# W1 W2^T computed one row block at a time beside value tiles 13 to 20, with W1 turned wholly by DMA, x by DMA from tile 8, and the constant row loaded behind tiles 22 and 27

## The chip, the cores and the metric

The kernel runs on one Trainium2 chip, on eight NeuronCores. Every core takes one batch element (4096 rows of 1024 numbers) and all the weights, and no core needs another. The metric is the device time in microseconds (us) of the slowest core, the median over several executions. Engines are named as in the profile: PE (TensorE matmul), PEld (its weight loads), DVE (VectorE), ACT (ScalarE), POOL (GpSimd), SP (SyncE, which here only issues DMAs).

## The reference, cut to what matters

```python
xn = layernorm(x)                                  # x: (8, 4096, 1024)
Q = xn @ W1 + b1;  K = xn @ W2 + b2;  V = xn @ W3 + b3
attn = softmax(Q @ K.T / 32)
att = (attn @ V) @ W4 + b4
# W_real, W_imag (512 x 512) are sums of products of the small G1, G2 factors
real = xn_r @ W_real.T - xn_i @ W_imag.T + bias_real     # xn_r, xn_i: halves of xn
imag = xn_r @ W_imag.T + xn_i @ W_real.T + bias_imag
out = x + att + concat(real, imag)
```

## The kernel before, in words

The weights are folded. W34 = W3 W4 replaces the pair (W3, W4), so that "value tile" k is V[k] = xn[k] W34 for the 128 rows of tile k. A = W1 W2^T replaces (W1, W2): scores are xn A xn^T, with some bias terms. The program has three stretches.

1. **Start.** W3 is turned (transposed) and W34 is computed.
2. **Value tiles 0 to 30.** For each of them, PE runs 16 matmuls of 128x512 (`v_half`, L642, two halves of 8, into the accumulators `pf` and `po` in turn) and ACT moves the result to `V` (`evict_v`). The input of a tile comes down a chain over four engines: SP loads x of tile k+4 into one of four buffers (L216); DVE takes mean and variance (`stats`); ACT makes the reciprocal deviation (`ln_rstd`); DVE makes the shift (`shift`, L340); POOL writes the normalised bf16 tile into one of two buffers `xnn` (`ln_apply`, L289); then the tile is turned into `XT`. For k < NPE (12) PE turns it: `turn`, eight 128x128 transposes into a bank of `ring`, moved out by DVE or ACT in turn (`evict_group`, by the parity of `seq`). From k = NPE on, SP issues a DMA transpose (L214). DVE, ACT, PE, POOL and SP each have the steps k written out in program order, and all engines execute strictly in that order, waiting on semaphores.
   Between the value tiles PE also turns W2 (groups `w2` in steps 1 to 8) and row blocks 0 to 3 of W1 (groups `w1` in steps 9 to 12); row blocks 4 to 7 of W1 are turned by DMA (L223, two behind tile 13 and two behind tile 14). After value tile 15 (AFOLD = 16) PE stops the value tiles and does the weight stretch: the small columns `cc` (L747, L750), eight row blocks of A (L760, 16 matmuls each, into `pf`/`po`) and the row u (L768), while DVE does most of its 21 remaining weight operations (`weight_op`, the G1 x G2 products) and ACT moves the blocks to A. Then value tiles 16 to 30 follow.
   The buffer A first holds the raw W1 (POOL loads it in pairs of row blocks at steps 4, 6, 7, 9).
   Behind tile 31 SP loads b4 and the two bias halves, each spread over 128 partitions (L225 to L229); DVE adds them to the constant row `cb` (L432, L434), and ACT waits for the second sum (L546) before the first move of `g_group(0)`.
3. **Attention.** `g_group(0)` (L672, 64 matmuls over four banks of `ring`, moved to `GT` by ACT at L550) stands before value tile 30. For each of 32 row tiles: scores (L788), the complex layer (L801, L808, L815), values (L830), softmax on DVE and ACT; one more `g_group` for every four row tiles.

The profiled kernel's code, with its line numbers, follows.

Of the kernel before, what the change touches and what calls it, by code (L numbers as in the profile page):

```python
# [16 lines left out]
NT = T // 128  # L17
NTB = T // 512
NGRP = NT // 4
AFOLD = 16  # L20

NPE = 12


def build_nc():
# [61 lines left out]
    bias_in = GT[:, 0:4, :].rearrange("p a n -> p (a n)").bitcast(F32)  # L87
# [3 lines left out]
    W2T = V[:, 16:24, :]  # L91
# [55 lines left out]
    s_xtp, s_vmm, s_w2tp, s_w1tp = sem("xtp"), sem("vmm"), sem("w2tp"), sem("w1tp")  # L147
# [24 lines left out]
    d_w1t = sem("d_w1t")  # L172
# [17 lines left out]
    groups = ([("w3", m) for m in range(8)] + [("xn", 0), ("xn", 1)]  # L190
              + [g for k in range(AFOLD) for g in step_groups(k)])
# [12 lines left out]
    def sync_program(e):  # L204
# [6 lines left out]
        for k in range(NT):  # L211
            e.wait_ge(s_lnap, k + 1)
            if k >= NPE:
                e.dma_start_transpose(XT[:, :, rows(k)], xnn[k % 2]).then_inc(d_xt[k % 2], 16)  # L214
            if k + 4 < NT:
                e.dma_start(xg[k % 4], x_d[rows(k + 4), :]).then_inc(d_xg[k % 4], 16)  # L216
            if k in (13, 14):

                if k == 13:
                    e.wait_ge(s_w2tp, 8)  # L220
                e.wait_ge(d_w1[k - 11], 16)
                for m in (2 * k - 22, 2 * k - 21):
                    e.dma_start_transpose(W1T[:, :, rows(m)], W1raw[:, m, :]  # L223
                                          ).then_inc(d_w1t, 16)
        e.dma_start(b4_in, bass.AP(b4_d.tensor, 0, [[0, 128], [1, 1024]])).then_inc(d_bb, 16)  # L225
        e.wait_ge(s_wdv, 28)
        e.dma_start(bias_in[:, 0:512], bass.AP(br_d.tensor, 0, [[0, 128], [1, 512]])
                    ).then_inc(d_bb, 16)
        e.dma_start(bias_in[:, 512:1024], bass.AP(bi_d.tensor, 0, [[0, 128], [1, 512]])  # L229
                    ).then_inc(d_bb, 16)  # L230
# [30 lines left out]
    def gpsimd_program(e):  # L261
# [36 lines left out]
        for k in range(NT):  # L298
# [4 lines left out]
            elif k in (4, 6, 7, 9):  # L303
                if k == 4:
                    e.wait_ge(s_gtp, 4)
                n = (4, 6, 7, 9).index(k)
# [22 lines left out]
    def vector_program(e):  # L329
# [15 lines left out]
        def evict_group(g):  # L345
# [3 lines left out]
            e.wait_ge({"w3": s_w3tp, "xn": s_xtp, "w2": s_w2tp, "w1": s_w1tp}[kind], n + 1)  # L349
            dst = {"w3": W3T, "xn": XT, "w2": W2T, "w1": W1T}[kind]  # L350
            e.tensor_copy(dst[:, :, rows(n)], pt[0]).then_inc(s_pt[0], 1)

        def step(k):
            if k + 3 < NT:
                shift(k + 3)
            if k < AFOLD:
                for g in step_groups(k):
                    evict_group(g)
# [24 lines left out]
        def weight_ops(n0, n1):  # L383
            for n in range(n0, n1):
                weight_op(n)

# [17 lines left out]
        weight_ops(0, 7)  # L404
# [15 lines left out]
        for h in range(2):  # L420
            e.wait_ge(s_ubm, 2)
            e.tensor_copy(ub[:, 512 * h:512 * (h + 1)], bank[2 + h]).then_inc(s_ub, 1)
        weight_ops(12, 21)
        e.wait_ge(s_ub, 2)
        e.reduce_sum(su[:, :], ub[:, :], axis=AX.X).then_inc(s_su, 1)
        for k in range(AFOLD, NT):
            step(k)
            if k < AFOLD + 7:
                weight_op(21 + k - AFOLD)
        e.wait_ge(d_bb, 48)  # L430
        e.wait_ge(s_w34e, 6)
        e.tensor_add(cb[:, :], cb[:, :], b4_in).then_inc(s_cbe, 1)  # L432
        e.wait_ge(s_cbe, 1)
        e.tensor_add(cb[:, :], cb[:, :], bias_in).then_inc(s_cbe, 1)  # L434
# [77 lines left out]
    def scalar_program(e):  # L512
# [7 lines left out]
        def evict_group(g):  # L520
# [3 lines left out]
            e.wait_ge({"w3": s_w3tp, "xn": s_xtp, "w2": s_w2tp, "w1": s_w1tp}[kind], n + 1)  # L524
            dst = {"w3": W3T, "xn": XT, "w2": W2T, "w1": W1T}[kind]
# [6 lines left out]
        def step(k):  # L532
            if k >= 1 and k != AFOLD:
                evict_v(k - 1)
            if k < AFOLD:
                for g in step_groups(k):
                    evict_group(g)
# [3 lines left out]
        def evict_g(g):  # L541
            for c in range(8):
                e.wait_ge(s_gmm, 8 * g + c + 1)
                if c == 0:
                    if g == 0:
                        e.wait_ge(s_cbe, 2)  # L546
# [42 lines left out]
        for k in range(AFOLD):  # L589
            step(k)  # L590
        evict_v(AFOLD - 1)
        for n in range(8):
            e.wait_ge(s_am, n + 1)
            e.activation(A[:, n, :], big[(n + 1) % 2][:, :], AF.Identity).then_inc(s_ae, 1)
        for k in range(AFOLD, NT - 1):
# [27 lines left out]
    def tensor_program(e):  # L623
        def turn(g):
# [5 lines left out]
            else:  # L630
                d_w, raw, done = {"w3": (d_w3[n], W3raw, s_w3tp),
                                  "w2": (d_w2[n // 2], W2raw, s_w2tp),
                                  "w1": (d_w1[n // 2], W1raw, s_w1tp)}[kind]
# [8 lines left out]
        def v_half(k, h):  # L642
            if h == 0:
# [3 lines left out]
                elif k in (AFOLD, AFOLD + 1):  # L647
                    e.wait_ge(s_ae, k - AFOLD + 7)
# [9 lines left out]
        def g_group(g):  # L658
            for c in range(8):
# [4 lines left out]
                elif c == 0:  # L664
                    e.wait_ge(s_ae, 8)
                    for k in (0, 1):
                        e.wait_ge(s_pt[k], (len(groups) - 1 - k) // 2 + 1)
                    e.wait_ge(*turned(NT - 2))
                    e.wait_ge(*turned(NT - 1))
# [64 lines left out]
        for k in range(AFOLD):  # L734
            gs = step_groups(k)
            for g in gs:
                turn(g)
            v_half(k, 0)
            v_half(k, 1)


        e.wait_ge(d_w1t, 64)
        for b in range(2):
# [154 lines left out]
```

## Time and profile before

| | us |
|---|---|
| median of 3 executions | 1297.14 |
| fastest | 1293.47 |
| profiled execution, its own time | 1296.3 |
| span of its slowest core (6) | 1294.7 |
| span of its fastest core (2) | 1287.4 |

A span is the time from the first to the last instruction of a core. PE is busy in 1276.1 us of the span. The chain of work that ended last gives PE 97% of its time, and most of it is scores (34%) and values (33%) of the attention stretch. The value tiles of stretch 2 (L652) are 8% and the whole of stretch 2 ends some 220 us into the span. The rest of the document speaks of the first 220 us. "Lines" and "waits" of the profile group instructions; the timeline merges instructions of one line that follow each other (x2 is two of them).

### The profile page before, as it was taken

Reading aid. Unit: us, or ns where it says so; the run is one execution under the profiler, and the core shown is the slowest. Engines: PE = TensorE matmul, PEld = TensorE weight load, DVE = VectorE, ACT = ScalarE, POOL = GpSimd, SP = SyncE. Lnnn points to the kernel's source line nnn. Section 1 sums busy time; section 2 is a strip of 40 time slices with the busy share of each in tenths; the row PEclk is TensorE's granted clock in tenths of the full one; section 3 lists DMA queues with packets and bytes.
Section 4 is the critical chain, followed back from the end, with each engine's and each line's share of the span. In section 5 each row is a group of like instructions: output and inputs, shape, how many; then the busy total and the mean of one; then the engine's idle time right before and its main releaser. Section 6 shows DMA issues by size and latency. Waiting matters only on the chain.

```text
span 1294.7 us, 16471 instructions; the slowest of 8 cores (1287.4 to 1294.7 us)
## 1 busy us (share of the span) xinstructions
PE 1276.1 (99%) x6142; PEld 588.7 (45%) x6142; DVE 522.5 (40%) x860; ACT 329.4 (25%) x463; POOL 169.5 (13%) x123
## 2 busy tenths in 40 slices
PE   6999998999999999999999999999999999999998
PEld 3555443444444444444444444444444444444444
DVE  4455661444144424442344333333433244414442
ACT  2453332312321122222112321122222212221111
POOL 2232132111011111111111111111111011101110
PEclk8999999999999999999999999999999999999999
DMA  9879294122222213321223223220233122322222
GB/s 134 202 188 203 49 196 73 33 66 66 65 65 65 66 33 82 76 71 33 66 65 79 52 52 79 66 66 33 65 79 80 39 65 66 65 65 66 65 66 66
DMA packets 178846, 100.74 MB, mean 78 GB/s; under 512 B 160824, under 2 KB 162896, under 8 KB 178768
## 3 DMA queue, kind: packets, MB, share of 16 engines
q1 hardware_dynamic: 173152, 91.28, 29.5%
q0 software_dynamic: 5408, 8.39, 4.4%
q8 instruction: 50, 0.82, 0.3%
q14 instruction: 28, 0.23, 0.1%
q10 hardware_dynamic: 208, 0.02, 0.0%
HBM read 51.43 MB, written 16.78 MB: 53 GB/s over the span
## 4 chain that ended last, share of the span: by engine, by line
PE 97%; DMA 2%; issue 0%; DVE 0%; POOL 0%; SPq 0%; ACT 0%; POOLq 0%; DVEq 0%; ACTq 0%
PE ring L788 34%; PE po L830 33%; PE ring L672 8%; PE pf L652 4%; PE po L652 4%; PE pf L815 2%; PE pf L801 2%; PE pf L808 2%; PE po L709 1%; PE ring L639 1%; PE pf L760 1%; PE po L760 1%; PE pf L709 1%; DMA V<-W 1%; DMA GT<-bim 1%; PE po L861 1%
## 5 line engine op out<-in xcount | busy, mean ns | idle before, releaser
L788 PE MATMUL ring<-XT,GT 128*128 128x512 bf16 x2048 | 447.4, 379 | 0.2 <-ACT Et L611 0.2
L830 PE MATMUL po<-V,ET 128*128 128x512 bf16 x1984 | 438.3, 379 | 0.0
L788 PEld LDWEIGHTS ring<-XT,GT 128*128 128x128 bf16 x2048 | 200.3, 98 | 242.0 <-issue 0.6
L830 PEld LDWEIGHTS po<-V,ET 128*128 128x128 bf16 x1984 | 194.1, 98 | 234.1
L475 DVE TENSOR_REDUCE mx<-ring 128x1 f32<-128x512 f32 x256 | 176.8, 691 | 210.8 <-PE ring L788 210.6
L501 DVE SCALAR_TENSOR_TENSOR xr<-po,rrv,xr 128x1024 f32<-128x1024 f32 x31 | 39.8, 1284 | 419.8 <-PE po L830 419.8
L326 POOL TENSOR_TENSOR xr<-xr,cb 128x1024 f32<-128x1024 f32 x32 | 75.0, 2343 | 939.6 <-DVE junk L480 939.6
L606 ACT ACTIVATE S<-ring 128x512 f32<-128x512 f32 x128 | 76.4, 597 | 423.7 <-DVE mx L475 423.6
L611 ACT ACTIVATE Et<-ring,ngm 128x2048 bf16<-128x2048 f32 x32 | 63.0, 1968 | 300.4 <-DVE ngm L494 300.4
L672 PE MATMUL ring<-XT,A 128*128 128x512 bf16 x512 | 113.7, 383 | 3.3 <-ACT GT L550 3.3
L672 PEld LDWEIGHTS ring<-XT,A 128*128 128x128 bf16 x512 | 50.4, 99 | 65.2 <-issue 5.9
L550 ACT ACTIVATE GT<-ring,cc 128x512 bf16<-128x512 f32 x64 | 43.7, 688 | 87.5 <-PE ring L672 79.2
L616 ACT ACTIVATE Et<-S,ngm 128x2048 bf16<-128x2048 f32 x32 | 63.7, 1990 | 0.0
L652 PE MATMUL pf<-ET,XT 128*128 128x512 bf16 x256 | 57.9, 379 | 0.4 <-ACT ET L558 0.4
L652 PE MATMUL po<-ET,XT 128*128 128x512 bf16 x256 | 57.9, 379 | 0.0
L452 DVE TENSOR_TENSOR xr<-xr,pf 128x1024 f32<-128x1024 f32 x32 | 39.1, 1221 | 3.8 <-DVE xr L447 0.5
L480 DVE SCALAR_TENSOR_TENSOR junk<-xr,ub 128x1024 bf16<-128x1024 f32 x32 | 38.9, 1216 | 0.0
L323 POOL TENSOR_TENSOR XS<-XT 128x512 bf16<-128x512 bf16 x32 | 36.8, 1149 | 11.1 <-DVE cb L434 8.5
L652 PEld LDWEIGHTS pf<-ET,XT 128*128 128x128 bf16 x256 | 24.7, 98 | 29.1 <-issue 0.5
L652 PEld LDWEIGHTS po<-ET,XT 128*128 128x128 bf16 x256 | 24.8, 98 | 28.8
L490 DVE TENSOR_TENSOR mxr<-mxv,rrow 128x1 f32<-128x1 f32 x32 | 33.8, 1055 | 5.9 <-DVE mxv L487 5.9
L801 PE MATMUL pf<-Wf,XT 128*128 128x512 bf16 x128 | 32.9, 379 | 0.0
(104 smaller groups left out, 641.8 us busy)
## 6 DMA issues: line engine op xcount, KB each, us to landing
xr<-x SPq DMA_DIRECT2D x40, 512.0 KB, 3.3
out<-xr SPq DMA_DIRECT2D x31, 512.0 KB, 2.6
S<-x SPq DMA_DIRECT2D x16, 512.0 KB, 6.1
Et<-x SPq DMA_DIRECT2D x8, 512.0 KB, 5.8
V<-W POOLq DMA_DIRECT2D x2, 1024.0 KB, 16.6
V<-W POOLq DMA_DIRECT2D x8, 256.0 KB, 18.4
V<-W POOLq DMA_DIRECT2D x4, 512.0 KB, 20.0
A<-W POOLq DMA_DIRECT2D x4, 512.0 KB, 8.9
```

The source lines that it names most:

```text
L326: e.tensor_tensor(xr[:, i % 2, :], xr[:, i % 2, :], cb[:, :], ALU.add).then_inc(s_cba, 1)
L475: e.reduce_max(mx8[:, tb:tb + 1], bank[tb % 4], axis=AX.X).then_inc(s_smx, 1)
L501: e.scalar_tensor_tensor(xr[:, o % 2, :], po[:, :], rrv[:, 0:1], xr[:, o % 2, :], ALU.mult, ALU.add).then_inc(s_cmb, 1)
L550: e.activation(GT[:, c, :], bank[c % 4], AF.Identity, bias=cc[:, c:c + 1]).then_inc(s_gev, 1)
L606: e.activation(S[:, tb * 512:(tb + 1) * 512], bank[tb], AF.Identity).then_inc(s_scp, 1)
L611: e.activation(Et[:, 2048:4096], ring[:, :], AF.Exp, bias=ngm[:, 0:1], scale=SCALE, accum_out=r8[:, i % 2, 1:2]).then_inc(s_exp, 1)
L616: e.activation(Et[:, 0:2048], S[:, :], AF.Exp, bias=ngm[:, 0:1], scale=SCALE, accum_out=r8[:, i % 2, 0:1]).then_inc(s_exp, 1)
L652: mm = e.matmul(big[(k + 1) % 2][:, h * 512:(h + 1) * 512], XT[:, j, rows(k)], W34[:, j, h * 512:(h + 1) * 512], start=(j == 0), stop=(j = ...
L672: mm = e.matmul(bank[c % 4], A[:, k, rows(c)], XT[:, k, g * 512:(g + 1) * 512], start=(k == 0), stop=(k == 7))
L788: mm = e.matmul(bank[tb % 4], GT[:, c, rows(i % 4)], XT[:, c, tb * 512:(tb + 1) * 512], start=(c == 0), stop=(c == 7))
L801: mm = e.matmul(pf[:, 512:1024], XT[:, c, rows(i)], Wf[:, c, 512:1024], start=(c == 0), stop=(c == 3))
L830: mm = e.matmul(po[:, v * 512:(v + 1) * 512], ET[:, i % 2, tj, :], V[:, tj, v * 512:(v + 1) * 512], start=(tj == 16), stop=(tj == 15))
```

## The change

- AFOLD is 13. The weight stretch is taken apart: row block m of A is computed by `a_block(m)` in step 13+m, ahead of that step's value tile, into banks 2 and 3 of `ring`, half by half; ACT moves each half to A in the same step. The small columns are computed behind value tile 9, and the row u behind value tile 20.
- NPE is 8: PE turns x tiles 0 to 7 only. All of W1 is turned by DMA, two row blocks behind the x transposes of tiles 14, 16, 18 and 20, each pair with its own semaphore `d_w1t[p]`. POOL loads raw W1 at steps 8, 10, 12, 14. The turned W2 lies in the last quarter of `XT`, so that the DMA transpose of tile 24 waits for the last block of A.
- DVE does two weight operations in each of steps 10 to 16 and one in each of steps 17 to 23, and takes `cc` and the row u in steps 10 and 21.
- b4 is loaded behind tile 22 and added in DVE's step 24; the biases are loaded behind tile 27 and added in step 28. ACT's first move of `g_group(0)` waits for the weight operations instead of for the constant row. The wait for tiles 30 and 31 stands at the last block of the first scores.

```diff
-AFOLD = 16
-NPE = 12
+AFOLD = 13
+NPE = 8
-    bias_in = GT[:, 0:4, :].rearrange("p a n -> p (a n)").bitcast(F32)
+    bias_in = xr[:, 1, :]
-    W2T = V[:, 16:24, :]
+    W2T = XT[:, :, 3072:4096]
     def step_groups(k):
         w2 = [("w2", k - 1)] if 1 <= k < 9 else []
-        w1 = [("w1", k - 9)] if 9 <= k < 13 else []
-        return ([("xn", k + 2)] if k + 2 < NPE else []) + w2 + w1
+        return ([("xn", k + 2)] if k + 2 < NPE else []) + w2
...
             if k >= NPE:
+                if k == 24:
+                    e.wait_ge(s_am, 16)
                 e.dma_start_transpose(XT[:, :, rows(k)], xnn[k % 2]).then_inc(d_xt[k % 2], 16)
             if k + 4 < NT:
                 e.dma_start(xg[k % 4], x_d[rows(k + 4), :]).then_inc(d_xg[k % 4], 16)
-            if k in (13, 14):
-                if k == 13:
+            if k in (14, 16, 18, 20):
+                p = (k - 14) // 2
+                if p == 0:
                     e.wait_ge(s_w2tp, 8)
-                e.wait_ge(d_w1[k - 11], 16)
-                for m in (2 * k - 22, 2 * k - 21):
+                e.wait_ge(d_w1[p], 16)
+                for m in (2 * p, 2 * p + 1):
                     e.dma_start_transpose(W1T[:, :, rows(m)], W1raw[:, m, :]
-                                          ).then_inc(d_w1t, 16)
...
+                                          ).then_inc(d_w1t[p], 16)
+            if k == 22:
+                e.dma_start(b4_in, bass.AP(b4_d.tensor, 0, [[0, 128], [1, 1024]])
+                            ).then_inc(d_bb, 16)
+            elif k == 27:
+                e.wait_ge(s_cbe, 1)
...
-            elif k in (4, 6, 7, 9):
+            elif k in (8, 10, 12, 14):
...
-        for k in range(AFOLD):
+        for k in range(NT):
             step(k)
-        e.wait_ge(s_cm, 1)
-        e.tensor_copy(cc[:, :], bank[2][:, 0:9]).then_inc(s_c, 1)
-        weight_ops(7, 12)
...
+            if k == 10:
+                e.wait_ge(s_cm, 1)
+                e.tensor_copy(cc[:, :], bank[2][:, 0:9]).then_inc(s_c, 1)
+            if 10 <= k < 17:
+                weight_op(2 * k - 13)
+                weight_op(2 * k - 12)
+            elif 17 <= k < 24:
+                weight_op(k + 4)
...
+            if k == 24:
+                e.wait_ge(d_bb, 16)
+                e.tensor_add(cb[:, :], cb[:, :], b4_in).then_inc(s_cbe, 1)
+            elif k == 28:
+                e.wait_ge(d_bb, 48)
+                e.tensor_add(cb[:, :], cb[:, :], bias_in).then_inc(s_cbe, 1)
...
+        def a_block(m):
+            e.wait_ge(d_w1t[m // 2], 32)
+            for h in range(2):
+                if m >= 1:
+                    e.wait_ge(s_ae, 2 * m + h - 1)
+                elif h == 0:
+                    e.wait_ge(s_c, 1)
+                for j in range(8):
+                    mm = e.matmul(bank[2 + h], W1T[:, j, rows(m)],
+                                  W2T[:, j, h * 512:(h + 1) * 512],
+                                  start=(j == 0), stop=(j == 7))
+                mm.then_inc(s_am, 1)
```

The order on PE before, from value tile 11's neighbourhood on: the rows at L639 are turns, those at L652 value tiles, L747/L750 the small columns, L760 row blocks of A.

```order
L639 MATMUL ring<-XS,A 128x128 x8
L652 MATMUL pf<-ET,XT 128x512 x16
L652 MATMUL po<-ET,XT 128x512 x16
L652 MATMUL pf<-ET,XT 128x512 x16
L652 MATMUL po<-ET,XT 128x512 x16
L747 MATMUL ring<-b1c,V 128x1 x64
L750 MATMUL ring<-b1c,ub 128x1 x8
L760 MATMUL pf<-V 128x512 x16
L760 MATMUL po<-V 128x512 x16
L768 MATMUL ring<-V,ub 128x512 x16
```

The same place of the changed kernel, from value tile 9 on (line numbers are those of the changed file: L654 is a value tile, L740/L743 the small columns, L755 a row block of A).

```order
L654 MATMUL po<-ET,XT 128x512 x16
L740 MATMUL ring<-b1c,XT 128x1 x64
L743 MATMUL ring<-b1c,ub 128x1 x8
L654 MATMUL pf<-ET,XT 128x512 x16
L654 MATMUL po<-ET,XT 128x512 x16
L654 MATMUL pf<-ET,XT 128x512 x16
L755 MATMUL ring<-XT,V 128x512 x16
L654 MATMUL po<-ET,XT 128x512 x16
L755 MATMUL ring<-XT,V 128x512 x16
```

The small columns have moved ahead by six value tiles, three value tiles (10, 11, 12) stand between them and the first block of A, and from there on a block of A and a value tile alternate.

DVE in the changed kernel, from the last row of step 10's statistics through the first rows of step 11 (L422 takes the small columns, L379 are weight operations, L349 is the shift of tile 14, L340 begins the statistics of tile 15).

```order
L345 TENSOR_SCALAR XS<-XS 128x1 [waits bna]
L422 COPY cc<-ring 128x9 [waits cm]
L379 TENSOR_TENSOR GT<-Wf,junk 128x1024 [waits wdv] x2
L349 TENSOR_SCALAR nmr<-XS,rstd 128x1 [waits rstd]
L340 BN_STATS XS<-Et 128x6 [waits d_xg3]
```

Before, the same instructions of tile 14 stood ahead of the small columns (L418), with those of tiles 15 to 18, and nothing was waited for between them but the chain itself; now the shift of tile 14 stands behind PE's small columns and two weight operations.

SP in the changed kernel around the first pair of W1 (L217 is the DMA transpose of an x tile, here tile 14 in the first row, L219 the load of an x tile, L227 the DMA transposes of W1).

```order
L217 DMA_TRANSPOSE XT<-Et 128x8x128 [waits lnap]
L219 DMA xr<-x 128x1024
L227 DMA_TRANSPOSE V<-A 128x8x128 [waits w2tp,d_w10]
L227 DMA_TRANSPOSE V<-A 128x8x128
L217 DMA_TRANSPOSE XT<-Et 128x8x128 [waits lnap]
L219 DMA Et<-x 128x1024
```

Before, the first pair stood behind tile 13 and nothing on PE needed it until after value tile 15; now it stands behind tile 14, and PE needs it ahead of value tile 13.

## Rows read from the trace of the kernel before

**Rows 1.** Spans and granted clock of single cores
```profile
core 1: 1291.6 us, clock 0.996
core 3: 1289.8 us, clock 0.996
core 6: 1294.7 us, clock 0.995
```

**Rows 2.** PE's waits up to 330 us, core 6: total, times, longest
```profile
PE ring L672 <- ACT GT L550: 3.3, 1, 3.3
```

**Rows 3.** The same view, cores 1 and 7
```profile
PE ring L672 <- ACT GT L550: 1.2, 1, 1.2
...
PE ring L672 <- ACT GT L550: 3.0, 1, 3.0
```

**Rows 4.** The chain that ended last, core 6: start, length, what
```profile
90.63 3.45 PE pf L652 x16
94.08 0.89 PE ring L639 x16
...
122.07 0.20 PE ring L750 x8
...
197.07 11.11 DMA GT<-bim
...
209.68 1.24 DVE cb L434
...
211.89 8.75 PE ring L672 x32
```

**Rows 5.** The chain, core 7, at the same place
```profile
210.82 7.07 PE ring L672 x32
```

**Rows 6.** Stretches: PE, PEld, DVE, ACT, POOL busy; granted clock, DMA share, GB/s
```profile
54.00:120.00 66.00, 65.61 (x435) 35.09 (x434) 35.72 (x90) 32.97 (x60) 21.16 (x21) 1.00 0.88 196
...
214.00:218.00 4.00, 4.00 (x14) 1.63 (x13) 0.00 (x0) 1.38 (x2) 0.00 (x0) 0.67 0.00 0
```

**Rows 7.** Timeline of DVE, core 6: start, length
```profile
98.59 0.21 DVE L342 TENSOR_SCALAR nmr<-XS,rstd 128x1 f32<-128x1 f32 x1 [0.70 <-ACT rstd L517]
...
122.48 2.56 DVE L373 TENSOR_TENSOR GT<-Wf,junk 128x1024 f32<-128x1024 f32 x2
125.14 1.23 DVE L380 TENSOR_TENSOR GT<-GT 128x1024 f32<-128x1024 f32 x1
...
132.75 1.29 DVE L422 COPY ub<-ring 128x512 f32<-128x512 f32 x2 [3.73 <-PE ring L768]
...
146.86 0.20 DVE L342 TENSOR_SCALAR nmr<-XS,rstd 128x1 f32<-128x1 f32 x1
...
148.78 1.23 DVE L373 TENSOR_TENSOR GT<-Wf,junk 128x1024 f32<-128x1024 f32 x1
```

**Rows 8.** Timeline of POOL, core 6, tiles 8 and 13
```profile
76.96 1.19 POOL L295 TENSOR_SCALAR Et<-S,rstd,nmr 128x1024 bf16<-128x1024 f32 x1 [2.45 <-DVE nmr L342]
...
99.04 1.20 POOL L295 TENSOR_SCALAR Et<-S,rstd,nmr 128x1024 bf16<-128x1024 f32 x1 [3.50 <-DVE nmr L342]
```

**Rows 9.** Timeline of SP's queue, core 6, tile 13 and W1
```profile
100.31 1.23 SPq L214 DMA_TRANSPOSE XT<-Et  x1
101.60 0.57 SPq L216 DMA_DIRECT2D S<-x  x1
102.33 1.24 SPq L223 DMA_TRANSPOSE V<-A  x1
```

**Rows 10.** SP's DMA lines: landings of L223, then L214
```profile
DMA to landing us min/median/max: 4.6/4.8/5.1
...
DMA to landing us min/median/max: 3.0/3.9/6.9
```

**Rows 11.** Issues on the page: KB each, median us to landing
```profile
A<-W POOLq DMA_DIRECT2D x4, 512.0 KB, 8.9
xr<-b SPq DMA_DIRECT2D x1, 512.0 KB, 7.6
```

More of the change, by code:

```diff
@@ L171, in build_nc @@
     d_g2, d_bb, d_bc = sem("d_g2"), sem("d_bb"), sem("d_bc")
-    d_w1t = sem("d_w1t")
+    d_w1t = [sem(f"d_w1t{k}") for k in range(4)]
     d_w2 = [sem(f"d_w2{k}") for k in range(4)]
@@ L355, in step @@
                 shift(k + 3)
-            if k < AFOLD:
-                for g in step_groups(k):
-                    evict_group(g)
+            for g in step_groups(k):
+                evict_group(g)
             if k + 4 < NT:
@@ L403, in vector_program @@
         e.wait_ge(s_g1x, 2)
-        weight_ops(0, 7)
+        for n in range(7):
+            weight_op(n)
         evict_group(("w3", 4))
@@ L588, in scalar_program @@
         evict_group(("xn", 1))
[L589 to L595, printed above, removed]
+        for k in range(NT - 1):
             step(k)
@@ L732, in tensor_program @@
         fold34(17, 18)
-        for k in range(AFOLD):
-            gs = step_groups(k)
-            for g in gs:
-                turn(g)
[L738 to L743, printed above, removed]
-            e.wait_ge(s_pt[b], (len(groups) - 1 - b) // 2 + 1)
-        for m in range(8):
-            for j in range(8):
-                e.matmul(bank[2][:, m:m + 1], W2T[:, j, rows(m)], b1c[:, j:j + 1],
-                         start=(j == 0), stop=(j == 7))
@@ L773, in tensor_program, with small_c @@
-        for k in range(AFOLD, NT - 1):
+        def small_c():
+            for b in range(2):
+                e.wait_ge(s_pt[b], (len(groups) - 1 - b) // 2 + 1)
+            for m in range(8):
+                for j in range(8):
+                    e.matmul(bank[2][:, m:m + 1], W2T[:, j, rows(m)], b1c[:, j:j + 1],
+                             start=(j == 0), stop=(j == 7))
+            for j in range(8):
+                mm = e.matmul(bank[2][:, 8:9], b2rep[:, j, :], b1c[:, j:j + 1],
+                              start=(j == 0), stop=(j == 7))
+            mm.then_inc(s_cm, 1)
@@ new lines, in a_block @@
+        def a_block(m):
+            e.wait_ge(d_w1t[m // 2], 32)
+            for h in range(2):
+                if m >= 1:
+                    e.wait_ge(s_ae, 2 * m + h - 1)
+                elif h == 0:
+                    e.wait_ge(s_c, 1)
+                for j in range(8):
+                    mm = e.matmul(bank[2 + h], W1T[:, j, rows(m)],
+                                  W2T[:, j, h * 512:(h + 1) * 512],
+                                  start=(j == 0), stop=(j == 7))
+                mm.then_inc(s_am, 1)
@@ new lines, in u_row @@
+        def u_row():
+            for h in range(2):
+                e.wait_ge(s_ae, 15 + h)
+                for j in range(8):
+                    mm = e.matmul(bank[2 + h], b2rep[:, j, :],
+                                  W1T[:, j, h * 512:(h + 1) * 512],
+                                  start=(j == 0), stop=(j == 7))
+                mm.then_inc(s_ubm, 1)
+        for k in range(NT - 1):
+            for g in step_groups(k):
+                turn(g)
+            if AFOLD <= k < AFOLD + 8:
+                a_block(k - AFOLD)
@@ L777, in tensor_program @@
             v_half(k, 1)
+            if k == 9:
+                small_c()
+            elif k == AFOLD + 7:
+                u_row()
         def scores(i, blocks):
             for tb in blocks:
+                if i == 0 and tb == NTB - 1:
+                    e.wait_ge(*turned(NT - 2))
+                    e.wait_ge(*turned(NT - 1))
                 if tb == 0 and i % 4 == 0:
```

97 lines of the change are left out of this document (30 added, 67 removed).

## The prediction

> **What bounds the kernel now.** I read the spans of the cores first [rows 1]: they lie within 8 us of each other, so a gain must come on nearly every core, above all on the slowest. The chain that ended last is 97% PE, so time is saved only by less work on PE, by a shorter wait of PE, or by a higher clock. Nearly all of PE's waiting lies in the first 55 us, which the change leaves alone. One wait is in reach: 3.3 us at L672, the first `g_group` [rows 2]. The chain [rows 4] shows who is late there: the bias load that begins at 197.07 lands after 11.11 us, DVE's second addition starts at 209.68 and takes 1.24, then ACT makes its first move, and PE resumes at 211.89. This wait differs by core: 3.0 us on core 7, 1.2 on core 1 [rows 3], none on core 3.
>
> The wait costs more than its length on core 6. The 32 matmuls behind it take 8.75 us there [rows 4] and 7.07 on core 7 [rows 5], because the granted clock falls: 0.67 on average between 214 and 218 us [rows 6], a mix of 1.2 and 2.4 GHz. That is 1.7 us more.
>
> **Less work on PE.** A turn (eight transposes) takes 0.45 us on the chain, two take 0.89 [rows 4]. The change takes eight turns away: x tiles 8 to 11, in steps 6 to 9, and W1's blocks 0 to 3, in steps 9 to 12. 8 x 0.445 = 3.6 us. The value tiles (3.45 us each), the eight blocks of A, the small columns and the row u are as many as before and only stand elsewhere. The Trainium skill (TensorE: Matmul & The Clock Gate, Part 4: PE-mode transpose) gives about 275 ns for one transpose in a kernel; by it the 64 transposes would be 17.6 us. The row has them 56 ns apart, and the sum goes by the row.
>
> **The wait at L672.** ACT now waits there for the weight operations, done in DVE's step 23, instead of the constant row. Nothing else is late: ACT would be free after value tile 28. So 3.3 us go on core 6, with the 1.7 of the clock; 3.0 and 0.2 on core 7 (7.07 against two value tiles' 6.9), 1.2 and 0.2 on core 1, nothing on core 3.
>
> **A new wait at the first block of A.** `a_block(0)` needs the first two blocks of W1, which SP issues behind tile 14. I count from the end of the small columns, call it S. In the changed order DVE waits for S, takes `cc`, does two weight operations, and only then the shift of tile 14. The small columns end at 122.27 [rows 4], and the instruction behind two weight operations starts at 125.14 [rows 7]: S + 2.87. From shift to POOL's start is 98.59 to 99.04, +0.45 [rows 7, 8]; from there to SP's transpose 1.27, to the x load 1.29, to the first W1 transpose 0.73 [rows 8, 9]; that takes 1.24 and a gap of 0.04, then the second starts, and lands 4.8 us later by the median [rows 10]. Sum: 2.87 + 0.45 + 1.27 + 1.29 + 0.73 + 1.28 + 4.8 = 12.7, and 0.1 until PE starts: S + 12.8. PE has value tiles 10, 11 and 12 in the meantime, 3 x 3.45 = 10.4. It waits some 2.5 us. The bounds: if the landing is the longest that a transpose shows, 6.9 us [rows 10], 4.5; if it is the shortest, 3.0, 0.6. I take 2.5, since the row of the same four W1 transposes has only 4.6 to 5.1. None of the three value tiles can cover more: tile 13 stands behind the block.
>
> **The later pairs** are covered. DVE has 1.9 us of shift and statistics per step (146.86 to 148.78 [rows 7]) and 2.6 of weight operations, 4.5, so the shift of tile 16 comes 9.0 us after that of tile 14, and pair 1 lands at S + 21.7, while block 2 is 13.8 us behind block 0, at S + 26.6. Behind it PE's step is 6.9 us (a block and a value tile), longer than DVE's 4.5 and SP's (one x transpose, one load and, every other step, two W1 transposes: under 6 by [rows 9]). Here the cover is 5 us or more, and what would be late next is block 2.
>
> **x tiles 8 to 12 by DMA.** POOL ends tile 8 at 78.15 [rows 8]; a transpose issued then lands by 85.1 even at 6.9 us. Value tile 8 starts at 90.63 before [rows 4], three turns sooner now: 89.3. Cover 4.2 us at least. Tile 9 (POOL ends a step of PE, 4.3 us, later; its value tile starts 3.45 later) keeps 3.3, and tile 10 has the small columns ahead of it. Cost nothing.
>
> **The row u in DVE's step 21.** DVE waits for it (call its end U), copies it (1.3 [rows 7]), sums it (about as long), then shifts tile 25: U + 2.7. By the sums above its transpose is issued at U + 4.4 and lands by U + 11.3; PE needs it four value tiles behind U, 13.8. The cover is 2.5 us at the worst, for tiles 26 and 27 as much or more. Cost nothing.
>
> **The constant row.** b4 (7.6 us to land [rows 11]) is issued in the stretch of long steps, two of DVE's steps or more ahead of its use. Biases are issued ahead of tile 28's transpose in SP's queue; that transpose is issued about 10 us before its value tile. The 11.11 us of [rows 4] had b4's load and an x load beside it, so it is an upper bound; at that bound tile 28 would be about 1 us late. Cost nothing. The second sum ends some 20 us before POOL's first `XS`, which PE needs only after the first scores.
>
> **The sum.** Core 6: -3.6 - 3.3 - 1.7 + 2.5 = -6.1, so 1288.6. Core 1: 1291.6 - 3.6 - 1.4 + 2.5 = 1289.1. Core 3: 1289.8 - 3.6 + 2.5 = 1288.7. The slowest is then near 1289.1, 5.6 us below 1294.7. The profiled execution took 1296.3, which gives 1290.7; the median shown is 0.8 higher, which gives 1291.5. I say 1291.0. Its own range, by the new wait's 0.6 to 4.5 us: 1288.8 to 1293.5.
>
> **The rivals.**
> - **No wait at the first block (1288.5).** For it: the wait hangs on a chain of seven small terms, and one of them could overlap better. Against it: each is a difference of starts in the same order of instructions, and 2.5 us would have to vanish.
> - **The new wait brings the low clock (1293).** On core 6 a 3.3 us wait was followed by a clock of 0.67 and 1.7 us; on core 7 one of 3.0 was not. At 2.5 to 4.5 us the new wait can do the same: 1291.0 + 1.7, and more if it is longer.
> - **The chain of x tiles runs dry at tiles 8 to 12, and the kernel is slower (1300).** DMA engines are 0.88 busy between 54 and 120 us [rows 6], and the change puts four more transposes there and shifts W1's loads (8.9 us to land [rows 11]) beside them. With two buffers `xnn`, a pair of tiles takes one landing plus 1.4 us. At 6.9 us that is 4.2 per tile against PE's 3.45 to 3.9, paid out of the lead: nothing. From a landing of about 8 us PE begins to wait. At 12 us a tile takes 6.7, and over tiles 8 to 12 some 15 us are lost less the lead of 4: +11 on 1291 less the new wait's 2.5, which is then covered, 1300. The Trainium skill (DMA: Bandwidth & Descriptors, Queues, rings and completion order) has each DMA engine take turns between the queues with work, packet by packet, so W1's loads on POOL's queue would slow SP's transposes. By that rule I would give this rival more; but SP's x loads shared the engines with W1's in the same way before.
> - **The change moves the end without gain (1296).** Behind the biases tile 28, or behind row u tile 25, PE waits as much as it saves, about 5 us. At the worst landings worked out above the one has 2.5 us to spare and the other is 1 us short, so one of them must be 5 us worse than its bound.
>
> **How the numbers follow.** Forecast 0.50, no wait 0.15, low clock 0.13, chain dry 0.10, no gain 0.12. The likeliest gives 1291.0. The range drops the far end of the chain-dry case and keeps the others: from 1286.0 (no wait, and 2.5 us of scatter, as the executions shown lie 3.7 us apart) to 1298.0. A gain of 2% is 26 us, which is about what can be told from no change here, and it would need more than all of stretch 2's waits; 26 us lost needs the dry chain on every tile. So faster 0.01, same 0.96, slower 0.03.
>
> **What would show it.** PE's waits: the one at L672 gone on all cores; a new one of 0.6 to 4.5 us at L755 released by the DMA `V<-A`, once, and none at L654. The timeline: POOL's tile 14 starts 3.3 us behind the small columns' end. PE's span from the first value tile to `g_group`: 3.6 us shorter, 2.5 of it given back. The prediction is wrong if L654 waits for `XT<-Et`, if the granted clock falls around 110 us, or if the wait at L672 stays.

## The result, and the profile after

The changed kernel takes 1300.84 us (median of 8 executions), the kernel before 1295.62 us in executions alternating with them. The ratio is 1.0053, 95% interval 1.0044 to 1.0063: half a per cent slower. That is within the 2% either way that I had given 0.96, but on the other side of "before" than I forecast, and above my range, whose high end was 1298. (All ratios here leave out executions in which one die ran at a lower clock than the other; some medians contain them.)

The spans of the profiled execution (1301.33 us) fall into two groups, which those of before do not [rows 1]. Two cores of each group:

```profile
core 2: 1294.1 us, clock 0.997
core 3: 1298.8 us, clock 0.992
...
core 6: 1293.6 us, clock 0.997
core 7: 1299.8 us, clock 0.992
```

From the page: the total of PE (TensorE), the groups of `g_group` and of the blocks of A with the wait ahead of them on the right, and POOL's loads of W1.

```profile
PE   1273.9 (98%) x6078; PEld 585.4 (45%) x6078; DVE 520.3 (40%) x856; ACT 327.7 (25%) x467; POOL 171.5 (13%) x123
L672 PE MATMUL ring<-XT,A 128*128 128x512 bf16 x512 | 111.8, 379 | 0.0
L755 PE MATMUL ring<-XT,V 128*128 128x512 bf16 x128 | 31.6, 404 | 9.7 <-DMA V<-A 9.7
A<-W POOLq DMA_DIRECT2D x4, 512.0 KB, 7.4
```

PE is busy 2.2 us less than before (1276.1), and the wait of [rows 2] at L672 is 0.0. In its place stands 9.7 us ahead of the first block of A. PE's waits on core 7 (the longest of this kind) and on core 6 (the shortest): total, times, longest.

```profile
PE ring L755 <- DMA V<-A: 9.7, 1, 9.7
...
PE pf L654 <- DMA XT<-Et: 1.0, 1, 1.0
...
PE ring L755 <- DMA V<-A: 6.4, 1, 6.4
```

On the cores 0 to 7 the wait at L755 is 9.1, 6.8, 6.8, 9.3, 9.6, 8.7, 6.4 and 9.7 us. I had 2.5, and 4.5 at the most. The chain that ended last on core 7 shows who is late (start, length, what; L302 is POOL's normalising, L217 the transpose of an x tile, L219 an x load, L227 a transpose of W1; a landing is counted from the start of its issue in SP's queue):

```profile
78.27 8.09 DMA XT<-Et
...
87.79 8.45 DMA XT<-Et
...
97.67 8.00 DMA XT<-Et
...
105.83 1.83 POOL Et L302
...
107.72 1.23 SPq L217
...
109.00 0.56 SPq L219
...
109.73 5.14 SPq L227
...
114.92 4.04 DMA V<-A
...
119.20 6.30 PE ring L755 x16
```

The three landings are those of x tiles 8, 10 and 12. POOL's timeline says the same from its side: it cannot write tiles 10, 12 and 14 before the tile two ahead of each has left its buffer `xnn`.

```profile
86.52 1.19 POOL L302 TENSOR_SCALAR Et<-xr,rstd,nmr 128x1024 bf16<-128x1024 f32 x1 [3.97 <-DMA XT<-Et]
...
96.40 1.20 POOL L302 TENSOR_SCALAR Et<-S,rstd,nmr 128x1024 bf16<-128x1024 f32 x1 [6.05 <-DMA XT<-Et]
...
105.83 1.82 POOL L302 TENSOR_SCALAR Et<-xr,rstd,nmr 128x1024 bf16<-128x1024 f32 x1 [6.05 <-DMA XT<-Et]
```

Pairs of tiles are 9.9 and 9.4 us apart, where PE's two value tiles take 6.9. So the x tiles lose their lead on PE, and tile 14, behind which the first pair of W1 is issued, comes late. On core 7 the loss can be put down piece by piece. The small columns end at 97.89 (S); the forecast had the block begin at S + 12.8, it begins at S + 21.3:

| piece | forecast | core 7 | later by |
|---|---|---|---|
| S to tile 14's shift (102.10) | 2.87 | 4.21 | 1.3 |
| shift to POOL's start (105.83) | 0.45 | 3.73 | 3.3 |
| POOL to SP's transpose | 1.27 | 1.89 | 0.6 |
| x transpose, x load, to the first W1 transpose (109.73) | 2.02 | 2.01 | 0.0 |
| first W1 transpose in SP's queue | 1.28 | 5.19 | 3.9 |
| landing of the second | 4.8 | 4.04 | -0.8 |
| to PE's start | 0.1 | 0.24 | 0.1 |

Together 8.5 us. All that is large in it is a DMA: the statistics of tile 14 began 3.05 us late for want of their x load, POOL waited for tile 12's landing, and an issue on SP that took 1.24 us in [rows 9] took 5.14. That an issue can take longer stood in the trace of before: its four transposes of W1 spent 1.23 to 2.77 us each in SP's queue on core 6, and I took the value of the short ones, the first of each pair (shortest, median and longest, in ns):

```profile
L223 SPq DMA_TRANSPOSE V<-A x4: 1232/1906/2765, 102.3 to 109.7; - x4
```

The stretches (busy times of the engines, granted clock, DMA share, GB/s), after on core 7:

```profile
78.00:108.00 30.00, 29.04 (x217) 14.69 (x216) 19.21 (x44) 12.31 (x24) 10.38 (x11) 1.00 0.94 193
108.00:120.00 12.00, 2.32 (x10) 0.77 (x8) 7.77 (x12) 1.43 (x3) 2.97 (x3) 0.77 1.13 224
120.00:128.00 8.00, 8.00 (x28) 3.15 (x27) 1.31 (x3) 1.49 (x4) 0.86 (x1) 0.71 1.07 223
```

and before on core 6, the same stretch and one in which a 512 KB x load and one transpose go with each value tile:

```profile
78.00:108.00 30.00, 30.00 (x206) 16.26 (x204) 17.77 (x45) 15.96 (x28) 9.19 (x9) 1.00 0.83 182
...
156.70:184.30 27.60, 27.60 (x130) 12.52 (x129) 21.23 (x47) 10.54 (x24) 9.56 (x8) 1.00 0.97 205
```

The last row is the one I should have read: a load and a transpose per 3.45 us already keep the DMA engines 0.97 busy, and the changed kernel puts POOL's four loads of W1 on top of just that. The row is a warning and not a price: in it the x transposes land after 3.3 to 4.7 us, and the kernel before has no stretch with W1's loads and x transposes together. The granted clock shows the second cost: 0.71 behind the wait, so that the 16 matmuls of the first block take 6.30 us instead of 3.45. This happens on every core, with 5.0 to 6.4 us.

### The profile page after: what moved, and what is told of

The parts are those of the page before. It is cut to its first block, busy times and chain, and to the rows that moved or that the text cites. A ratio compares the mean times of both kernels' runs of the same rounds, so it can differ in the third digit from the quotient of the medians.

```text
span 1299.8 us, 16354 instructions; the slowest of 8 cores (1293.6 to 1299.8 us)
## 1 busy us (share of the span) xinstructions
PE 1273.9 (98%) x6078; PEld 585.4 (45%) x6078; DVE 520.3 (40%) x856; ACT 327.7 (25%) x467; POOL 171.5 (13%) x123
## 4 chain that ended last, share of the span: by engine, by line
PE 95%; DMA 3%; POOL 1%; SPq 1%; issue 0%; DVE 0%; ACT 0%; POOLq 0%; DVEq 0%; ACTq 0%
PE ring L795 34%; PE po L837 33%; PE ring L672 9%; PE po L654 3%; PE pf L654 3%; PE ring L755 2%; PE pf L822 2%; PE pf L808 2%; PE pf L815 2%; DMA XT<-Et 2%; PE po L709 1%; PE pf L709 1%; DMA V<-W 1%; PE ring L643 1%; PE po L868 1%; PE pf L868 1%
## 5 line engine op out<-in xcount | busy, mean ns | idle before, releaser
L672 PE MATMUL ring<-XT,A 128*128 128x512 bf16 x512 | 111.8, 379 | 0.0
L672 PEld LDWEIGHTS ring<-XT,A 128*128 128x128 bf16 x512 | 50.1, 98 | 60.4
L654 PE MATMUL pf<-ET,XT 128*128 128x512 bf16 x256 | 57.9, 379 | 1.4 <-DMA XT<-Et 1.0
L654 PE MATMUL po<-ET,XT 128*128 128x512 bf16 x256 | 57.9, 379 | 0.0
L755 PE MATMUL ring<-XT,V 128*128 128x512 bf16 x128 | 31.6, 404 | 9.7 <-DMA V<-A 9.7
L654 PEld LDWEIGHTS pf<-ET,XT 128*128 128x128 bf16 x256 | 24.6, 98 | 30.5 <-issue 2.0
L654 PEld LDWEIGHTS po<-ET,XT 128*128 128x128 bf16 x256 | 24.9, 98 | 29.3
## 6 DMA issues: line engine op xcount, KB each, us to landing
V<-W POOLq DMA_DIRECT2D x4, 512.0 KB, 20.4
```

Source lines behind the costliest of these rows:

```text
L654: mm = e.matmul(big[(k + 1) % 2][:, h * 512:(h + 1) * 512], XT[:, j, rows(k)], W34[:, j, h * 512:(h + 1) * 512], start=(j == 0), stop=(j = ...
L672: mm = e.matmul(bank[c % 4], A[:, k, rows(c)], XT[:, k, g * 512:(g + 1) * 512], start=(k == 0), stop=(k == 7))
L755: mm = e.matmul(bank[2 + h], W1T[:, j, rows(m)], W2T[:, j, h * 512:(h + 1) * 512], start=(j == 0), stop=(j == 7))
```

## The experiments

Three theories stood against each other. **The DMA theory:** W1's loads at steps 8 to 14 share the engines with x's loads and transposes, and the late landings cause the long wait. **The order theory** (O in the expectations): the long wait comes from DVE's order, with `cc` and two weight operations ahead of tile 14's shift. **The buffer theory:** the two `xnn` buffers turn a longer landing into a slower chain. The kernel before ran beside every group, with medians of 1291.8 to 1292.7 us. They ran later, on two chips, and the changed kernel did not run again beside them. So versions are compared by their ratios to the kernel before, and a difference of 0.1% between two of them is not told from none.

**W1's loads earlier**, as in the kernel before, all else as in the changed kernel:

```diff
-            elif k in (8, 10, 12, 14):
+            elif k in (4, 6, 7, 9):
```

> The changed kernel, but POOL loads the raw W1 at steps 4, 6, 7, 9, as before the change, instead of 8, 10, 12, 14. Theory D (DMA contention): in the changed kernel the DMA transposes of x tiles 8 to 14 land after 7 to 8 us because W1's loads and x's loads share the engines with them; with two buffers xnn POOL then turns out a pair of tiles in 9.5 us, and the first block of A waits 6.4 to 9.7 us. By D the landings of tiles 10 to 14 fall to 4 to 5 us here, PE's wait at the first block to 2.5 to 4 us (what the order on DVE leaves), and the time to 1292 to 1296. Theory O (the order on DVE, the prediction's own): wait and time unchanged, 6.4 to 9.7 us and 1300 to 1301. Theory N (x loads and x transposes are enough to make landings of 8 us, W1's loads don't matter): unchanged too.

1294.03 us, ratio 1.0014 (1.0004 to 1.0024): some 5 us of the loss are back. The wait at L755 is 1.5 to 3.2 us. On core 0 the chain runs from the small columns over DVE, as in my forecast:

```profile
96.10 0.21 PE ring L743 x8
...
98.98 0.22 DVE nmr L349
...
100.69 1.23 SPq L217
...
102.71 1.23 SPq L227
...
103.99 4.47 DMA V<-A
...
108.71 3.61 PE ring L755 x16
```

S is 96.31 and the block begins at S + 12.4 (forecast 12.8). On core 1 it still comes down over landings (7.27, 6.81, 7.09), the wait is 3.2 us, and the block behind it takes 6.50 us at a clock of 0.72 between 108 and 120 us. The DMA theory holds for the wait and the time. The landings of 4 to 5 us that it expected did not come: from 70 to 108 us x tiles still land after 5.6 to 6.9 us by the median of a core and 9.2 at the longest, where the changed kernel has 6.6 to 8.2 and 9.0, and POOL still waits for landings on every core.

**x tiles 8 to 11 turned by PE again**, the rest of the change left:

```diff
-NPE = 8
+NPE = 12
```

> The changed kernel with NPE = 12: PE turns x tiles 8 to 11 again, four turns of 0.45 us, so 1.8 us more PE work. Theories D and N: the chain of landings starts only at tile 12, POOL is not held at tiles 10 and 12, tile 14 is held by one landing at most, the wait at the first block of A is 2.5 to 5 us instead of 6.4 to 9.7, and the time is 1296 to 1298. Theory O: the wait is unchanged and the time 1.8 us longer, about 1302.6.

Ratio 1.0046 (1.0028 to 1.0063), waits at L755 of 4.8 to 7.1 us. That is more than the 2.5 to 5 us expected, and the ratio is not told from the changed kernel's. The four x transposes were at most a part: tile 12, the first that goes by DMA here, still lands after 8.69 us on core 0, beside W1's loads, and SP's issue of tile 13 takes 3.90.

**The weight operations later**, so that DVE has nothing ahead of tile 14's shift:

```diff
-            if k == 10:
+            if k == 12:
                 e.wait_ge(s_cm, 1)
...
-            if 10 <= k < 17:
-                weight_op(2 * k - 13)
-                weight_op(2 * k - 12)
+            if 13 <= k < 20:
+                weight_op(2 * k - 19)
+                weight_op(2 * k - 18)
...
```

> The changed kernel, but DVE takes the small columns in step 12 instead of 10 and does its weight operations in steps 13 to 26 instead of 10 to 23, so that nothing of them stands ahead of the shift of tile 14. Theory O: the first block of A is held by that order, so its wait falls by about 2.9 us or more and the time to 1298 or less. Theories D and N: POOL's tile 14 waits for the landing of tile 12's transpose, not for DVE, so the wait at the first block stays at 6.4 to 9.7 us and the time at 1300 to 1301.

1299.11 us, ratio 1.0051 (1.0034 to 1.0069): no gain. The waits are 5.7 to 9.2 us. PE's waits on core 6:

```profile
PE ring L755 <- DMA V<-A: 9.2, 1, 9.2
PE pf L654 <- DMA XT<-Et: 0.6, 1, 0.6
```

The order theory falls as the cause of the long wait.

**Both together** (W1's loads early, the weight operations late):

> The changed kernel with both edits: W1's loads at steps 4, 6, 7, 9 and DVE's small columns in step 12 and weight operations in steps 13 to 26. In e1 the chain on core 0 ran over DVE's small columns and two weight operations to the first block (2.0 us of wait, 12.4 us from the small columns' end to the block; the prediction had 12.8), on cores 1 and 6 over landings of tile 8, 10 and 12 (3.2 and 2.8 us). If that is what they are, the wait goes on cores like 0 and stays at about 3 us on cores like 1, so that the slowest core and the time stay near e1's 1.0014, at 1.000 to 1.0015. If the order on DVE were the binding one everywhere, the wait would go on all and the time be 0.997 or less.

1294.10 us, ratio 0.9999 (0.9986 to 1.0012). Core 3 has no wait, the others 1.5 to 4.4: 3.9 on core 2, where the chain is landings (5.83, 8.75, 6.78), and the block takes 6.27. The expectation was that cores like core 0, whose chain ran over DVE, lose their wait. Core 0 has 4.4 us here, behind landings of 8.40 and 7.60. The chain of every core that waits comes down over landings, so with DVE's order out of the way too, landings are the limit. The interval does not tell the time from that of the loads alone (1.0014).

**Four buffers** `xnn` for tiles 8 to 19 instead of two, the loads of W1 left at 8 to 14:

```diff
-    xnn = [Et[:, 0:1024], Et[:, 1024:2048]]
+    xnn = [Et[:, 0:1024], Et[:, 1024:2048],
+           xr[:, 1, 0:512].bitcast(BF16), xr[:, 1, 512:1024].bitcast(BF16)]
...
+    def buf(k):
+        return k % 4 if NPE <= k < 20 else k % 2
...
```

> The changed kernel, W1's loads and transposes where it has them, but tiles 8 to 19 rotate over four bf16 buffers instead of two (the other two in xr's second buffer), so that POOL waits for the transpose of tile k-4, not k-2. If long landings act through the two buffers (latency), POOL is no longer held at tiles 10, 12 and 14, tile 14 is held by DVE's order only, and the wait at the first block of A falls from 6.4 to 9.7 us to what the order leaves plus the long landings of W1's own pair, 3 to 6 us; time 1296 to 1298 where the changed kernel has 1300. If the DMA engines are simply full (throughput), more transposes in flight only queue, the landings grow to 10 us or more, and the wait stays at 6 to 9 us.

1298.04 us, ratio 1.0046 (1.0028 to 1.0063), waits of 5.2 to 7.9 us at the first block. POOL waits for no landing any more. The time is now lost in SP's queue and in longer landings (up to 10.9 us). The chain of core 2:

```profile
96.14 5.97 SPq L221
...
107.18 4.14 SPq L231
...
111.38 4.01 DMA V<-A
...
115.63 6.11 PE ring L765 x16
```

L221 is the x transpose here. The DMA share between 78 and 108 us is 1.04 on this core, with 212 GB/s. The result lies between the two expectations: the waits are some 1 to 2 us shorter than the changed kernel's, the landings longer. The buffer theory explains the form of the delay (POOL held by a landing) and little of its size.

**W1's loads still earlier**, at POOL's steps 0 to 3:

```diff
+            if k < 4:
+                if k == 0:
+                    e.wait_ge(s_gtp, 4)
+                load_pair(W1raw, w1_d, k, d_w1[k])
...
-            elif k in (8, 10, 12, 14):
...
```

> The changed kernel, but POOL loads W1 at steps 0 to 3, long before tile 8, so that nothing but x loads and x transposes is on the DMA engines from tile 8 on; the pairs of W1 transposes stay behind tiles 14 to 20. If W1's loads are what fills the engines, POOL's pairs of tiles 10/12/14 come 6.9 to 7.5 us apart (two PE steps) instead of 9.5, POOL waits for no landing, and the first block of A waits 1.5 to 2.5 us on every core, as the order on DVE leaves it; time 0.997 to 1.000 of the kernel before. If x loads and x transposes alone are too much there, the pairs stay 8 us and more apart and the wait is 2 to 4 us on half the cores, as in e1_w1_loads_early (1.0014). W1's loads are then beside W2's, so a wait of PE for W2 or x in steps 1 to 6 would be new, 0 to 3 us.

1291.36 us, ratio 0.9991 (0.9980 to 1.0002). The waits at the first block (L754 here) are 1.8 to 2.8 us. POOL's waits on core 0 between 76 and 108 us, and the chain of that core:

```profile
POOL Et L302 <- DVE nmr L348: 23.3, 8, 5.1
```
```profile
96.76 0.21 PE ring L742 x8
...
99.64 0.22 DVE nmr L348
...
101.35 1.23 SPq L217
...
103.37 1.23 SPq L227
...
104.65 5.20 DMA V<-A
...
110.09 1.01 PE ring L754 x2
...
111.33 3.95 PE ring L754 x13
```

POOL waits for DVE alone, on this core as on all the others from 78 to 108 us, and the block begins 13.1 us behind S (96.97), with 2.8 us of wait. The landings of the x transposes of core 0 from 70 to 108 us, in the changed kernel and here:

```profile
DMA to landing us min/median/max: 6.8/7.8/8.9
...
DMA to landing us min/median/max: 3.1/3.4/5.3
```

On all cores the medians are 6.6 to 8.2 us there and 3.2 to 4.1 here, with 6.3 at the longest. Only the place of W1's loads differs, so they are what made the x transposes late. The 13.1 and 2.8 us are my sum for the new wait (12.8 and 2.5), measured where W1's loads do not meet the x tiles. Behind the wait the block takes 5.18 us with the gap between the pieces: the low clock can follow a wait this short.

**W1's transposes two tiles earlier as well**, behind tiles 12, 14, 16 and 18, with the loads of W1 at 4, 6, 7 and 9:

```diff
-            if k in (14, 16, 18, 20):
-                p = (k - 14) // 2
+            if k in (12, 14, 16, 18):
+                p = (k - 12) // 2
...
-            elif k in (8, 10, 12, 14):
+            elif k in (4, 6, 7, 9):
```

> The changed kernel with W1's loads at steps 4, 6, 7, 9 (as in e1_w1_loads_early) and its four pairs of transposes behind tiles 12, 14, 16, 18 instead of 14, 16, 18, 20. SP issues the first pair about two tiles sooner. In e1 the last PE wait of this stretch was 1.5 to 3.2 us at the first block of A; here the pair should land before value tile 12 ends on most cores, so that wait goes to 0 to 1 us, and with it the low clock on the core that had it (1291.3 us there against 1286 to 1290 elsewhere). Slowest span 1286 to 1287, time 0.995 to 0.998 of the kernel before. If the DMA engines have no room at all there, the tiles behind the pair (13, 14) come late instead, PE waits at L654, and nothing is gained over e1 (1.0014).

1287.81 us, ratio 0.9962 (0.9949 to 0.9974): faster than both kernels. No core waits for W1, for x or at L672 behind the first value tile. Core 7, SP's timeline, the chain and the stretch:

```profile
93.89 5.02 SPq L227 DMA_TRANSPOSE V<-A  x2
```
```profile
96.00 0.20 PE ring L743 x8
...
106.58 3.45 PE ring L755 x16
```
```profile
78.00:108.00 30.00, 30.00 (x222) 15.29 (x221) 20.82 (x47) 12.82 (x26) 9.04 (x8) 1.00 1.12 239
```

The pair leaves SP's queue by 98.91, and W1 lands within 6.5 us on this core at the longest, so by 105.4, ahead of 106.58. The DMA engines are as full as ever (1.12) and x tiles land after up to 9.0 us by 108, but what PE needs at 106 is no longer the last in the queue. The transposes two tiles earlier with W1's loads left at 8 to 14 were not run, so what that edit is worth without the other is not known.

**The constant row alone**, in the kernel before: b4 behind tile 22, the biases behind tile 27, ACT waiting for the weight operations.

```diff
+            if k == 22:
+                e.dma_start(b4_in, ...).then_inc(d_bb, 16)
+            elif k == 27:
+                e.wait_ge(s_cbe, 1)
+                e.dma_start(bias_in[:, 0:512], ...).then_inc(d_bb, 16)
+                e.dma_start(bias_in[:, 512:1024], ...).then_inc(d_bb, 16)
...
```

> The kernel before with one part of the change alone: b4 loaded behind tile 22 and added in DVE's step 24, the biases behind tile 27 and added in step 28, both in xr's second buffer, and ACT's first move of the first g_group waiting for the weight operations instead of the constant row. The prediction: the wait at L672 goes on every core, 0 to 3.3 us, and the low clock behind it on a core like core 6, so the time falls by 2 to 5 us below the kernel before. Rival: the biases ahead of tile 28's transpose in SP's queue hold a value tile up by as much, no gain.

1291.73 us, ratio 0.9995 (0.9985 to 1.0005): nothing. The wait at L672 is gone on all cores; three of them wait 0.6 to 1.4 us at a value tile for `XT<-Et`. These waits are no price of the moved loads: they lie at 116 to 118 us, behind W1's transposes, long before tile 22, and the kernel before has them at the same place (below). So the rival named there, a value tile held up by the biases, did not come.

**The kernel before once more**, one execution:

> The kernel before, unchanged, to have its trace from the chip on which the experiments ran. e4_row_alone took away the wait at L672 and gained nothing. If the slowest cores do not wait at L672 on this chip, the row of the slowest core has 0 to 1 us there and e4 is explained. If they wait 3 us as on the first chip, the moved loads must cost as much elsewhere.

1292.32 us. PE's waits on core 1, then on core 0:

```profile
PE ring L672 <- ACT GT L550: 0.6, 1, 0.6
...
PE po L652 <- DMA XT<-Et: 1.5, 1, 1.5
```

The wait at L672 is 0.6, 0.3 and 0.5 us on cores 1, 5 and 7 and absent on the others, where [rows 2, 3] had 3.3, 1.2 and 3.0. The gain I wrote down belonged to one execution, or to its chip, for this one ran on another; two executions can't tell which.

**The faster version with the constant row at its old place:**

```diff
-            if k == 22:
-                e.dma_start(b4_in, ...).then_inc(d_bb, 16)
-            elif k == 27:
...
+        e.dma_start(b4_in, ...).then_inc(d_bb, 16)
+        e.wait_ge(s_wdv, 28)
```

> e5_early_pair12 (0.9962 of the kernel before) with the constant row back behind tile 31, as before the change. PE reaches the first g_group 3.6 us sooner than in the kernel before, while the bias load ends no sooner, so the wait at L672 should be longer than before, 3 to 6 us on the slow cores, and the low clock can follow it: time 1.000 to 1.003 of the kernel before, so that the row's part of the change, worth nothing alone, is worth 4 us or more here. If DVE and POOL end their tiles sooner by the same 3.6 us, the wait is as before, 0 to 3 us, and the time 0.997 to 0.999.

1288.42 us, ratio 0.9970 (0.9956 to 0.9984). The interval overlaps that of the version with the row early (0.9962), so the row is worth 0.6 us by the medians and perhaps nothing, far from the 5 us that I had given it on core 6 and from the 4 us and more of the expectation. Core 7 is the only one that waits at `g_group` (L666 here), 0.3 us, with 7.07 us for the 32 matmuls behind it:

```profile
193.04 8.16 DMA GT<-bim
...
204.89 7.07 PE ring L666 x32
```

**Four turns fewer, alone**, in the kernel before:

```diff
-NPE = 12
+NPE = 8
```

> The kernel before with NPE = 8 alone: x tiles 8 to 11 are turned by DMA, W1 and the weight stretch stay as they were. PE has four turns of 0.45 us less. If the DMA engines had room, the time falls by 1.8 us (ratio 0.9986). If tiles 8 to 13 land late there as in the changed kernel, the value tiles or W1's transposes (due only behind value tile 15) have cover of 4 us and more, PE waits little, and the gain is 0 to 1.8; landings of tiles 8 to 11 should be 5 us and more beside W1's loads.

1290.88 us, ratio 0.9988 (0.9977 to 0.9999), which is 1.6 us; four turns by [rows 4] are 1.8. Landings of x tiles reach 8.8 us on core 6 here too, but no value tile waits, and nothing short of cover hangs on tile 14. So turning tiles 8 to 11 by DMA costs nothing where W1's loads are issued by step 9.

## Why the prediction was wrong, step by step

- **The step that failed: "x tiles 8 to 12 by DMA ... Cost nothing", with "a transpose issued then lands by 85.1 even at 6.9 us".** The 3.0 to 6.9 us of [rows 10] were measured in a kernel in which W1's loads were issued by step 9 and x transposes began at tile 12, so the two hardly met. In the changed kernel they meet, and core 7 lands tiles 8, 10 and 12 in 8.09, 8.45 and 8.00. My bound was an extreme of the wrong population. The x transposes alone cost nothing that shows (0.9988, in the kernel before); beside W1's loads in steps 8 to 14 they do not. The same holds for two terms of the sum for the new wait, which were priced from the same stretch: the 1.28 of SP's first W1 transpose was 5.19, and "shift to POOL's start" (0.45) was 3.73. In their place the runs show a wait of 6.4 to 9.7 us at the first block, where I had at most 4.5.
- **The rival that came true** is "the chain of x tiles runs dry", 1300 us with a chance of 0.10; 1300.8 was measured. It had the mechanism (pairs of tiles through two buffers, "from a landing of about 8 us PE begins to wait"), but not the place: it barely reached the value tiles (L654 waits 0 to 1.6 us). It reached the first block of A, because W1's first pair stands behind tile 14 in SP's queue. A chain that has lost its lead is felt first at whatever has least cover, and I had just worked out that the block had none. That the number fits is luck: the rival's 1300 came from landings of 12 us that cost 11 us at the value tiles, and the landings were 4.5 to 9.0 us; the loss came from one wait and the low clock behind it.
- **Why I gave it only 0.10.** I set the rule on queues aside with "SP's x loads shared the engines with W1's in the same way before". The x loads did, the x transposes did not: [rows 6] had 0.88 and 196 GB/s with W1's loads, and 156.70 to 184.30 us had 0.97 and 205 GB/s with loads and transposes of x. The DMA share of both was high, and the second row was there to read, as a reason for doubt. It does not show that there was no room: the version with W1's transposes two tiles earlier moves 239 GB/s, and landings in the second row's stretch (3.3 to 4.7 us on core 6) stay inside my bound. What I had no row of was the two kinds of traffic together. The Trainium skill (DMA: Bandwidth & Descriptors, Queues, rings and completion order) has each DMA engine take turns between the queues with work. The runs agree in that what stands in POOL's queue delays what stands in SP's: moving the four loads of W1 away took the wait from 6.4 to 9.7 us down to 1.5 to 3.2. That the engines do it by turns, no run here shows.
- **The new wait itself was right** where nothing else was in its way: S + 12.8 and 2.5 us forecast, S + 12.4 with 2.0 us (W1's loads at 4 to 9, core 0) and S + 13.1 with 2.8 us (at 0 to 3, core 0) measured.
- **The low clock behind it**, a rival with 0.13 and 1.7 us, came on every core, with 1.6 to 2.9 us for the first block. After short waits it is not regular: it came after 2.3 us on core 3 and not after 2.8 on core 6 of the version with W1's loads at 4 to 9, and after 2.1 us on core 7 of the version with the weight operations late as well.
- **A mis-sized term: the wait at L672 and its clock, 3.3 + 1.7 us.** The mechanism was right (it is gone wherever the row is early), the size was that of two cores in one execution. In the second trace of the kernel before, from another chip, it is 0.6 us at the most, and the row alone gave a ratio of 0.9995. Even in the first profile core 3 had none, and which core is the slowest changes from execution to execution.
- **Less work on PE, 3.6 us, was right.** Four turns alone gave 1.6 us (1.8 by the rows); the version without any of the waits gave 4.9 us (0.9962 of 1292.7, the interval reaches from 3.4 to 6.6), and 3.9 (0.9970) with the row at its old place.
- **The later pairs, the row u, b4 and the biases** cost nothing, as forecast: the chain of core 7 from 125.50 us to the first scores is PE without a gap.
- **The sum again, for core 7:** 1292.0 before, 3.6 less for the turns, 3.2 less at L672, 9.7 and 1.0 more for the two waits, 2.9 more for the clock in the first block: 1298.8, and 1299.8 was measured. Most of the last 1.0 us lies ahead of everything that was changed: value tile 0 of core 7 starts at 55.75 us, and at 54.91 in the profile of before.

Of the three signs of being wrong that I had written down, two came: L654 waits for `XT<-Et` on three cores, by 0.5 to 1.6 us, and the granted clock falls behind 108 us (0.77 from 108 to 120 on core 7). The third did not: the wait at L672 is gone.

What stays open: why cores 0, 3, 4 and 7 wait 9.1 us or more and cores 1, 2 and 6 under 7, with core 5 at 8.7 between them. In the stretch from 78 to 108 us cores 0, 3, 4 and 7 have a DMA share of 0.94 to 0.97 and 193 to 211 GB/s, cores 1, 2 and 6 have 1.04 or 1.05 and 225 to 227, and that goes with the two groups; core 5 has 1.04 and 215. The cores of the first group also start value tile 0 later, at 54.8 to 55.8 us against 54.1 to 54.5 on the other four. The cause is not shown.

## What to carry to other kernels

A landing time holds for the traffic in which it was measured: before pricing a moved transfer, add up what the stretch will carry, and look for a stretch that carries the same mix. Where there is none, as here, the old landing is no bound: a stretch 0.97 busy with x loads and transposes had landings of 3.3 to 4.7 us, and with W1's loads added they were 4.5 to 9.0. What PE needs soonest must be issued ahead of what merely keeps a stream going, and bulk loads belong ahead of the stretch in which a stream's transposes run; two numbers of the program, the tiles at which W1 is loaded and turned, decided here between 1.0053 and 0.9962. And a wait of a few microseconds in one profiled execution should be looked for on the other cores, and best in a second execution on another chip, before it is counted as a gain.

## What of the hardware was not expected

- A DMA transpose that takes 1.23 us in SP's queue can take 2.1 to 6.0 us when the DMA share is near 1, and holds up everything behind it there; others in the same stretch still take 1.23. Four buffers instead of two did not bring less of it: the seven x transposes from 70 to 108 us spend 12.5 to 18.6 us of SP's queue in the changed kernel, by core, and 12.6 to 20.4 with four.
- An x tile's transpose lands after 3.0 us at the best. Beside W1's loads (70 to 108 us of the changed kernel) it takes 4.5 to 9.0 us, at 193 to 227 GB/s, and with W1's loads at steps 0 to 3 it takes 3.0 to 6.3 us, at 191 to 207. On one core with four buffers it took up to 10.9.
- A stretch can show a DMA share of 1.12 and 239 GB/s with PE never waiting, and one of 0.94 and 193 GB/s with PE waiting 9.7 us: the share does not tell whether the transfer that matters is late.
